# Waiting for two stores at the first and fourth exponential, and moving a row of ones a round sooner

**Trace summary.** How to read it: one execution, slowest core, us unless ns; L and a number is a source line. 1 busy time by engine, 2 the same in 40 slices (tenths; PEclk the granted TensorE clock), 3 DMA queues, 4 the chain that set the end, 5 groups by cost and what they waited for, 6 DMA issues and landing times.

```text
span 318.1 us, 8289 instructions
## 1 busy us (share of the span) xinstructions
PE 278.4 (88%) x2996; PEld 163.3 (51%) x3002; DVE 252.9 (80%) x822; ACT 217.7 (68%) x407; POOL 83.6 (26%) x132
## 2 busy tenths in 40 slices
PE   0999877685869899899999999889899999999994
PEld 0655544353545556556666656544455555555552
DVE  7367767777879999999899986737989889885566
ACT  1588865344537687787778878638768769678674
POOL 7557864331292000994000001101101101100000
PEclk9999997879689999999999999999999999999997
DMA  6659999999404454000000000000010100101102
GB/s 168 108 162 284 267 261 300 302 340 356 140 4 101 104 142 105 4 4 8 6 6 4 4 4 5 3 0 0 2 33 1 35 10 23 33 1 34 35 0 66
DMA packets 25275, 27.57 MB, mean 87 GB/s; under 512 B 2566, under 2 KB 23430, under 8 KB 23686
## 3 DMA queue, kind: packets, MB, share of 16 engines
q1 hardware_dynamic: 24438, 26.95, 30.4%
q0 software_dynamic: 512, 0.13, 0.3%
q10 hardware_dynamic: 288, 0.00, 0.0%
HBM read 18.16 MB, written 8.39 MB: 83 GB/s over the span
## 4 chain that ended last, share of the span: by engine, by line
PE 52%; DVE 28%; issue 6%; DMA 5%; ACT 5%; SPq 4%; POOL 0%; DVEq 0%; another core or an unknown queue 0%
PE bank L1261 22%; DVE negmax L681 12%; PE bank L1043 6%; PE bank L1150 6%; PE bank L1007 5%; DMA op_most<-op_most 3%; SPq L259 3%; PE bank L1271 2%; DVE ctxn L759 2%; DMA scr<-qkp 2%; PE bank L1281 2%; PE bank L1181 2%; DVE work L643 1%; DVE xn L628 1%; DVE zmax L832 1%
## 5 line engine op out<-in xcount | busy, mean ns | idle before, releaser
L681 DVE TENSOR_REDUCE negmax<-bank 128x4 f32<-128x512 f32 x128 | 83.2, 683 | 15.4 <-PE bank L1043 14.6
L469 ACT ACTIVATE probs<-bank 128x512 f32<-128x512 f32 x128 | 74.1, 596 | 28.2 <-PE bank L1137 26.5
L1261 PE MATMUL bank<-w1t,xqT 128*128 128x512 f32 x192 | 88.4, 599 | 1.3 <-ACT bank L517 1.3
L1261 PEld LDWEIGHTS bank<-w1t,xqT 128*128 128x128 f32 x192 | 34.2, 190 | 33.8 <-issue 32.0
L357 POOL TENSOR_TENSOR rstd<-vare,minus_half 128x4 f32<-128x4 f32 x16 | 16.8, 1048 | 127.6 <-DVE vare L624 127.3
L1150 PE MATMUL bank<-probs,v_all 128*18 128x128 f32 x1024 | 44.5, 282 | 2.3 <-ACT probs L469 1.3
L1043 PE MATMUL bank<-op_most 64*128 64x128 bf16 x448 | 41.7, 226 | 5.2 <-DVE negmax L681 3.5
L1137 PE MATMUL bank<-op_most 64*128 64x128 bf16 x448 | 43.1, 224 | 0.0
L1043 PEld LDWEIGHTS bank<-op_most 64*128 64x128 bf16 x448 | 25.1, 97 | 24.2 <-DVE negmax L681 13.3
L339 POOL MEMSET op_most<- 128x512 f32 x56 | 26.5, 524 | 11.6 <-DVE xn L628 11.5
L556 ACT ACTIVATE z<-z,zsc 128x512 f32<-128x512 f32 x28 | 18.6, 710 | 15.9 <-DVE zsc L842 15.9
(11 more groups left out here) (136 smaller groups left out, 451.6 us busy)
## 6 DMA issues: line engine op xcount, KB each, us to landing
op_most<-scr SPq DMA_DIRECT2D x42, 256.0 KB, 8.6
scr<-qkp SPq DMA_DIRECT2D x6, 768.0 KB, 6.0
ctx_sb<-in_ctx_dram SPq DMA_DIRECT2D x8, 256.0 KB, 6.0
out_dram<-osb SPq DMA_DIRECT2D x7, 256.0 KB, 2.3
x_all<-in_x_dram SPq DMA_DIRECT2D x3, 512.0 KB, 8.0
scr<-op_most SPq DMA_DIRECT2D x2, 768.0 KB, 10.9
op_last<-scr SPq DMA_DIRECT2D x6, 256.0 KB, 4.6
x_all<-in_x_dram SPq DMA_DIRECT2D x2, 256.0 KB, 3.1
```

The costliest lines, as they stand in the source:

```text
L469: act.activation(probs[N % PRING][:, :], tbank[n % TRING][:, :], ACT.Exp, scale=SCALE).then_inc(S["exp_ok"], 1)
L681: dve.tensor_reduce(negmax[N // 8 % 2][:, b % 2, h0:h0 + 7:2], sbank[N % SRING][:, :].rearrange("p (h k) -> p h k", h=4), AX.X, ALU.max, n ...
L1261: last = pe.matmul(ybank[b][:, :], xqT[u][:, b, tap:tap + T], w1t[:, tap, :], start=False, stop=(tap == TAPS - 1), skip_group_check=True)
```

**Starting point.**

- median of 3 runs: 320.66 us (319.1 to 321.35)
- the profiled execution: time: 319.88 us
- the profiled execution: span: 318.1 us
- PE busy: 278.4 us (88%)
- DVE busy: 252.9 us (80%)
- ACT busy: 217.7 us (68%)
- POOL busy: 83.6 us (26%)
- chain that ended last, by engine: PE 52%, DVE 28%, issue 6%, DMA 5%, ACT 5%, SPq 4%
- mean granted TensorE clock: 0.962

**Task.**

```python
h = layernorm(x)
q, k, v = h @ Wq + bq, ctx @ Wk + bk, ctx @ Wv + bv       # split into 16 heads of 8
_, idx = top_k(norm(q), L // 2)                           # per head, over tokens
scores = q[idx] @ k[idx].T / sqrt(8)
full = zeros; full[idx] = softmax(scores) @ v[idx]
x = x + full @ Wo + bo

h = bit_linear(layernorm(x), w1)                          # activations to 8 bits, weights to -1, 0, 1
h = silu(depthwise_conv1d(h, conv_w, conv_b))             # 3 taps along the tokens
x = x + bit_linear(h, w2)
```

**Patch.** The waits for the last two stores of parts (groups 6 and 7) are taken out of `projections_over`, which GpSimd, ScalarE and VectorE all call. ScalarE alone keeps them: it waits for the store of group 6 (`NG - 2`) ahead of its first exponential and for that of group 7 ahead of its fourth (`N == 3`). Besides, `ones_rows(0, 2)`, the copy of the rows of ones of groups 0 and 1, is issued in round 2 of the projections ahead of the loads of group 0, where it was issued in round 3 behind the loads of group 1.

```diff
@@ projections_over, called by GpSimd, ScalarE and VectorE
             eng.wait_ge(S["v_ps"], NG)
             eng.wait_ge(S["k_less2"], NG)
             eng.wait_ge(S["v_sb"], NG)
-            for g in range(NG - 2, NG):
-                eng.wait_ge(part_st[g], 16)
@@ SyncE, the rounds of the projections
                 if g in (1, 2):
                     load_x(sp, 2 * g + 2, 2)
+                if g == 2:
+                    ones_rows(0, 2)
 
                 if g > 1:
                     load_products(g - 2)
-                if g == 3:
-                    ones_rows(0, 2)
                 if g == NG - 1:
                     move_max(sp, 0)
@@ ScalarE
             projections_over(act)
+            act.wait_ge(part_st[NG - 2], 16)
 
             def exponentials(t, n):
                 N = UNITS * t + n
                 act.wait_ge(S["t_done"], N + 1)
+                if N == 3:
+
+                    act.wait_ge(part_st[NG - 1], 16)
                 if N >= PRING:
                     act.wait_ge(S["pv_unit"], N - PRING + 1)
                 act.activation(probs[N % PRING][:, :], tbank[n % TRING][:, :], ACT.Exp, scale=SCALE).then_inc(S["exp_ok"], 1)
```

**Effect.** Run time went down by 0.85%.

Over 20 executions each, the changed kernel took 318.25 us and the kernel before 320.6 us (medians). The ratio is 0.9915 with a 95% interval of 0.9888 to 0.9943, about 2.7 us. Measured once more on another occasion it was 0.9933 (0.9895 to 0.9971). The ratios leave out the slowest executions of each kernel; over all executions of both occasions, but for one of the kernel before at 358.85 us with a mean granted clock of 0.743, the means are 318.49 us (32) and 320.25 us (54), a difference of 1.8 us with an interval of 1.0 to 2.6 us. The kernel became faster, by more than was forecast.

The account below looks back on a forecast made before the run. TensorE was taken to set the pace from the start of attention. Gains of 0.4 us there and 0.4 us in round 5 made 0.8 us of 320.66, about 319.9 us, with a range of 318.6 to 321.1 us.

Parts of the forecast that it names:

- The wait at the start of attention: Start of attention: freeing ScalarE (idle 1.05 us) and VectorE (0.78 us) from group 7's store gains 0.4 us.
- The fourth exponential has slack: Start of attention: ScalarE's fourth exponential keeps the store wait but starts well after the landing near 81.7 us.
- TensorE limits what is freed: Start of attention: TensorE, transposing masks until 82.28 us, can start at most about 0.4 us sooner, then sets the pace.
- The copy of ones: Projections, round 5: issued a round sooner, it lands in time, ending TensorE's 0.65 us wait; about 0.4 us net.
- The 0.2 us lost on the context load of group 5: Projections, round 5: the sooner copy queues ahead of this load, for which TensorE already idled 1.34 us; 0.2 us taken off.

Follow-up runs that it names:

- the change, maxima moved first: The changed kernel with SyncE's move of the first maxima issued ahead of the loads of group 5 instead of behind them: 318.26 us, 0.9952 of the kernel before.

**Why the kernel became faster, and where the forecast went wrong.**

The forecast was 319.9 us with a range of 318.6 to 321.1 us; the measured 318.25 us lies below it. The forecast added two gains of 0.4 us, one at the start of attention and one in round 5 of the projections. By the traces the first was sized at half of what it is, and the second was given back a round later. The main cause that the traces show is that VectorE and ScalarE no longer wait for the last store at the start of attention, 0.77 us in the mean. That is less than half of the 1.8 us by which the means of all executions differ.

**The wait at the start of attention, forecast at 0.4 us.** This is the step that failed, by its size. The forecast took the idle times of the one profile at hand, 1.05 us of ScalarE and 0.78 us of VectorE, and limited the gain to 0.4 us by TensorE's work beside them. That fits its execution, where the wait cost 0.45 us. A second trace of the same kernel had idle times of 3.13 and 2.86 us. The table has all traces with the loads of group 5 ahead of the last store. The stretch runs from VectorE's last copy of norms to its copy of the masks, and its last part from TensorE's transposes of the masks to the same copy.

| kernel | waits | store landed after | stretch, us | its last part, us |
|---|---|---|---|---|
| before | kept | 5.37 us | 4.59 | 2.54 |
| before, second trace | kept | 7.45 us | 6.67 | 3.18 |
| only the copy of ones moved | kept | 6.60 us | 5.83 | 2.90 |
| the same, second trace | kept | 5.60 us | 4.82 | 2.80 |
| the change | moved | not waited for | 4.61 | 2.09 |
| the change, second trace | moved | not waited for | 4.11 | 2.09 |
| only the waits moved | moved | not waited for | 4.10 | 2.08 |
| the change, maxima moved first | moved | not waited for | 4.10 | 2.08 |

With the waits kept the mean of the stretch is 5.48 us, with them moved 4.23 us. Not all of these 1.25 us are the store's. In three of the eight traces (before, second trace; only the copy moved, first trace; the change, first trace) TensorE first waited 0.28 to 1.24 us for the moved maxima, which the change doesn't touch, and two of the three are with the waits kept. The last part begins behind that wait. It takes 2.08 or 2.09 us in every trace with the waits moved and 2.54 to 3.18 us with them kept, 2.86 us in the mean: the wait for the store cost 0.45 to 1.1 us, 0.77 us in the mean and about twice the term of the forecast. The stretch with the wait is the store's landing time less 0.8 us in every row; without it TensorE's own work sets it. What makes the landing late is the traffic ahead of it: with the six loads of group 5 issued behind the store in the kernel before, and nothing else changed, no engine waited for it and the kernel's mean time was 1.5 us (within 1.1 us) below that of before. The same edit beside the sooner copy gave a stretch of 4.11 us with a last part of 2.09 us, as where the waits are moved.

The Trainium skill agrees, in "DMA: Bandwidth & Descriptors", section "Queues, rings and completion order": the transfers that SyncE issues go through one ring on each DMA engine, and "On each SDMA engine descriptors are consumed in ring order". By that, loads issued just ahead of a store delay it, as they do here.

**The fourth exponential has slack.** The forecast said that ScalarE can keep its wait for the last store at the fourth exponential at no cost, and that held: in none of the four traces with moved waits did ScalarE sit idle for a DMA there.

**TensorE limits what is freed.** The forecast took only part of the engines' idle time as a gain, because TensorE transposes masks meanwhile. That was right in kind. With the waits moved, VectorE's third maximum and ScalarE's third exponential wait for TensorE, and of VectorE's 0.78 us and 2.86 us of idle time in the two traces of before 0.45 and 1.1 us were to be had.

**The copy of ones, forecast at 0.65 us less 0.2 us.** The forecast was that TensorE's first scores in round 5 no longer wait for the copy, with 0.2 us lost on the context load behind it. From the context transposes of round 5 to the first scores, the two traces of the kernel before took 5.57 and 5.38 us, of which 0.65 and 0.48 us were waits for the copy; four traces with the copy sooner took 4.84 or 4.85 us. But where the granted clock happened to be low in that round, it took 6.43 us with the late copy (two traces) and 6.43 and 6.23 us with the sooner one, and nobody waited for the copy. That makes (0.73 + 0.53 + 0 + 0) / 4, about 0.3 us, in the mean of the four traces with the late copy. The 0.2 us lost on the context load of group 5 weren't found: TensorE's idle time for it ran from 0.16 to 1.54 us with the sooner copy and from 1.02 to 1.34 us without. A wait that was not forecast came up a round later, for the context load of group 6, of 0.58 to 1.15 us in those same four traces. It took the gain back: from the context transposes of round 5 to those of round 6 the two traces of before took 9.26 and 9.08 us, and those four 9.22, 8.88, 9.29 and 9.45 us. (In the two of before a low clock made the transposes just ahead of that mark longer, 1.1 us instead of 0.66 us; the sooner copy isn't ahead even so.) With the low clock in round 5 it is 9.72 and 9.73 us with the late copy and 9.72 and 9.52 us with the sooner one. So this term is a second miss: 0.4 us were forecast, and by the next round nothing of it is seen. By time, the sooner copy alone measured 1.0021 of before (0.9978 to 1.0063).

**What stays open.** The traces account for about 0.8 us of waits and for nothing sure of the copy, which is what the forecast had in all, against 1.8 us (1.0 to 2.6 us) by all executions. The times of the parts alone, 0.9987 (0.9952 to 1.0023) for the waits and 1.0021 for the copy, allow this division and don't prove it. Open, too, is the lead at the start of the stretch: the six traces with the sooner copy reach the copy of norms at 78.2 us in the mean, the four with the late one at 79.3 us, but the six alone spread over 3.2 us. Nor is it shown that the freed time lasts to the end: from the copy of the masks to the end of the span the four traces with the waits kept took 233.6 to 235.1 us, the four with them moved 233.6 to 235.8 us. The mean granted clock was 0.966 over 32 executions of the change and 0.963 over 57 of the kernel before, again without the one at 358.85 us. A straight line through all kernels' executions, with an offset for each kernel, gives some 1.9 us for each 0.01 of clock, so about 0.5 us go with that difference; whether the change brings it or chance does is not shown. At equal clock the change is 1.1 us below before, with an interval of 0.5 to 1.6 us, and that the 0.8 us can explain.

**What to carry to other kernels.**

A wait for a transfer that ends behind a busy queue has no one length: before pricing its removal, look at its landing time in several executions, and take the mean and not the one in the page. Take off, too, what another wait beside it would hold up anyway. Put such a wait at the first instruction that overwrites the data, or issue the transfers that nobody needs yet behind the one that is waited for. And where a profile is only a few us from another, compare a short stretch between two fixed marks, because the spans carry the clock of the whole execution with them; and follow a freed wait to the same mark a round later, because the next transfer may take it back.

**What the runs showed of the hardware.**

The same store, issued by the same program behind the same loads, landed 5.37 us after its issue in one execution and 7.45 us in another; with the loads behind it, it had landed within 4.8 us in the two traces of that order.

The granted clock of TensorE falls to half at different places from one execution to the next: from 100 to 130 us it was 0.94 in the first trace of the change and 1.00 in the second. It also differs between kernels that issue one transfer at different places. Windows of the kernel with only the waits moved, and of the second trace of the change:

```profile
44.00:46.00 2.00, 2.00 (x9) 1.67 (x10) 1.02 (x6) 0.83 (x2) 1.45 (x2) 0.50 0.98 237
```

```profile
44.00:46.00 2.00, 2.00 (x10) 1.16 (x9) 1.24 (x7) 1.19 (x3) 1.82 (x3) 1.00 1.02 250
```

At 0.50 (1.2 GHz) round 5 took, from the context transposes to the first scores, 6.43 us, and at 1.00 (2.4 GHz) 4.85 us. In both executions TensorE was busy for the whole 2 us shown. In the 2 us before them it was busy for 1.68 us with the clock already at 0.70 in the first, and for 1.38 us at 1.00 in the second, and in the 2 us before those for 0.66 and 0.68 us. What makes the clock fall in one and not in the other is not shown. A dip of this kind costs 1.6 us here, nearly what the whole change gains.
